# One more gathered column by one-token transfers, and the weight diagonals made by VectorE

### What is the reference?

```python
scores, idx = top_k(sim, 16)                    # per half of the key
index = idx0[..., :, None] + 128 * idx1[..., None, :]
final_scores, pk_idx = top_k(score, 16)         # 16 of 256 pairs
kv_scores = softmax(final_scores)               # [b, n, 8, 16]
ind = take(index, pk_idx) + head * 16384
k = einsum('bnhk,bnhkd->bnhd', kv_scores, keys_table[ind])
v = einsum('bnhk,bnhkd->bnhd', kv_scores, values_table[ind])
# then causal attention of q over k and v, @ Wo, a second
# graph-attention layer with an MLP, and a slice-attention/SSM layer
```

### What does the change do?

Five columns instead of four come by one-token DMAs, so that 123 are gathered and the last ring group has three columns. ScalarE issues 288 of these 640 transfers and SyncE 352. VectorE makes the diagonals, a group in one instruction, from an identity kept in a PSUM bank; that bank was the second one of stage a, which now has one: VectorE searches its scores in it, without ScalarE's copy. VectorE takes over the copies of the queries and keys of stage c. Slots 0 to 2 go ahead of the carried sums. The store of the output goes behind SyncE's transfers.

```diff
+BY_ROW = 5
+RING_COLUMNS = HEADS * TOPK - BY_ROW
-BY_RING = CARRIED - 1
+BY_RING = -(-RING_COLUMNS // GROUP) - (HEADS * GROUPS - CARRIED)
-BY_ROW = GROUP
-ACT_PARTS, ACT_FIRST, ACT_ROWS = 5, 4, 4
-STORE_AFTER = 9
+ACT_PARTS, ACT_ROWS = 9, 5
+ACT_FETCHED = (0, 6, 10, 16, 32)
+SIM_SLOTS = (9, 16, 21, 26)
+CARRIED_SLOT = 2
+DIAG_SLOT = 3
+TOP_SLOT, TOP_STEP = 13, 5
+def ring_columns(n):
+    return max(0, min(GROUP, RING_COLUMNS - n * GROUP))
...
+    m.eye = m.E0[:, 0:128]
...
@@ SyncE
                 for part in range(ACT_PARTS, BY_ROW * PARTS):
                     fetch_rows(part)
-                    if do_d and part - ACT_PARTS == STORE_AFTER:
-                        store()
+            if do_d:
+                sp.wait_ge(s["d_out"], 1)
+                sp.dma_start(dram["out"][d], m.dout[:, :]).then_inc(s["d_stored"], 16)
+            if do_g:
                 sp.wait_ge(s["row_in"], 16 * LOAD * (BY_ROW * PARTS - ACT_PARTS))
@@ GpSimd
-                for k in range(GROUP):
+                for k in range(ring_columns(n)):
                     pool.indirect_dma_start(
@@ TensorE
+            def sum_carried():
                 for n in range(IN_TURN, IN_TURN + BY_RING):
                     pe.wait_ge(s["gathered"][n % RING], gathered_by(c, n))
                     sum_group(HEADS - 1, n % GROUPS, n).then_inc(s["g_carried"], 1)
+            if do_c:
+                sum_rows()
...
+                if do_c and slot == CARRIED_SLOT:
+                    sum_carried()
@@ ScalarE
-                for k in range(GROUP):
-                    at = h * TOPK + r * GROUP + k
-                    last = act.activation(m.diag[:, before % DIAGS, k, :], m.ident[:, :], ACT.Copy,
-                                          scale=m.w_g[:, at:at + 1])
-                last.then_inc(s["g_diag"], 1)
...
+            if do_g and do_c:
+                act.wait_ge(s["row_used"], 1)
             for slot in range(SLOTS):
                 if do_g:
-                    diagonals(slot)
-                    fetch_rows(slot)
+                    fetch_rows(*fetched(slot))
+                if do_c and slot == DIAG_SLOT:
+                    act.wait_ge(s["g_carried"], BY_RING)
+                    copy(m.kv_c[:, HEADS - 1, :], m.G0[:, 0:ROW]).then_inc(s["hand_kv"], 1)
@@ VectorE
+            def diagonals(slot):
+                if slot == DIAG_SLOT:
+                    groups = range((slot - G_LAG + DIAG_AHEAD) // 2 + 1)
+                else:
+                    n, second = divmod(slot - G_LAG + DIAG_AHEAD, 2)
+                    groups = (n,) if slot > DIAG_SLOT and not second and n < HEADS * GROUPS else ()
+                for n in groups:
+                    if n == 0:
+                        dve.wait_ge(s["hand_w"], 1)
+                    if n >= DIAGS:
+                        dve.wait_ge(s["g_pe_used"], n - DIAGS + 1)
+                    elif do_c:
+                        dve.wait_ge(s["g_carried"], min(n + 1, BY_RING))
+                    at = n * GROUP
+                    dve.tensor_tensor(m.diag[:, n % DIAGS, :, :], over(m.eye, 128, GROUP, 128, 1),
+                                      over(m.w_g[:, at:at + GROUP], 128, GROUP, 128, 2), ALU.mult)\
+                        .then_inc(s["g_diag"], 1)
...
+                for first, at, ready, out in ((1, s["c_q_ps"], s["c_q"], m.cq), (3, s["c_k_ps"], s["c_k"], m.ck)):
+                    if k in (first, first + 1):
+                        half = k - first
+                        dve.wait_ge(at, half + 1)
+                        dve.tensor_copy(out[:, 4 * half:4 * half + 4, :], heads4((m.C0, m.C1)[half]))\
+                            .then_inc(ready, 1)
```

More of the change, by code:

```diff
@@ L294, in lay_out_memory @@
     for_name = lambda name: ctx.enter_context(nc.psum_tensor(name, [128, 512], F32))
-    m.A0, m.A1, m.G0 = for_name("A0"), for_name("A1"), for_name("G0")
+    m.A0, m.E0, m.G0 = for_name("A0"), for_name("E0"), for_name("G0")
+    m.eye = m.E0[:, 0:128]
     m.C0, m.C1 = for_name("C0"), for_name("C1")
@@ L361, in gathered_by @@
     def gathered_by(graph, n):
-        per_turn = HEADS * GROUPS // RING - (1 if n % RING == RING - 1 else 0)
-        return (graph * per_turn + n // RING + 1) * (16 * GROUP)
+        per_turn = sum(ring_columns(i) for i in range(n % RING, HEADS * GROUPS, RING))
+        so_far = sum(ring_columns(i) for i in range(n % RING, n + 1, RING))
+        return (graph * per_turn + so_far) * 16
     c_at = {(9 * k) // 4: k for k in range(26)}
@@ L395, in fetch_rows @@
                         .then_inc(s["row_in"], 16)
-            def store():
-                sp.wait_ge(s["d_out"], 1)
-                sp.dma_start(dram["out"][d], m.dout[:, :]).then_inc(s["d_stored"], 16)
             if do_g:
@@ L405, in _ @@
                     fetch_rows(part)
-                    if do_d and part - ACT_PARTS == STORE_AFTER:
-                        store()
+            if do_d:
+                sp.wait_ge(s["d_out"], 1)
+                sp.dma_start(dram["out"][d], m.dout[:, :]).then_inc(s["d_stored"], 16)
+            if do_g:
                 sp.wait_ge(s["row_in"], 16 * LOAD * (BY_ROW * PARTS - ACT_PARTS))
-            elif do_d:
-                store()
             if do_d:
@@ L460, in stage_a @@
                     pe.wait_ge(s["a_hTa"], 1)
-                    pe.matmul(m.A1[:, :], m.ahT[:, :], m.ahTa[:, :, :], start=True, stop=True).then_inc(s["a_scores"], 1)
+                    pe.matmul(m.A0[:, :], m.ahT[:, :], m.ahTa[:, :, :], start=True, stop=True).then_inc(s["a_scores"], 1)
                 if slot == 5:
@@ L466, in stage_a @@
                     pe.wait_ge(s["a_pT"], 1)
-                    pe.matmul(m.A1[:, 0:128], m.apT[:, :], m.ah[:, :], start=True, stop=True).then_inc(s["a_o"], 1)
+                    pe.matmul(m.A0[:, 0:128], m.apT[:, :], m.ah[:, :], start=True, stop=True).then_inc(s["a_o"], 1)
                 if slot == 8:
@@ L470, in stage_a @@
                     transpose(m.A0[:, 0:128], m.ah[:, :], 128).then_inc(s["a_h2T_ps"], 1)
-                if 9 <= slot < 13:
-                    k = slot - 9
+                if slot in SIM_SLOTS:
+                    k = SIM_SLOTS.index(slot)
                     if fold and k == 0:
@@ L476, in stage_a @@
                     pe.wait_ge(s["a_h2T"], 1)
-                    if k >= 2:
-                        pe.wait_ge(s["a_sims"], k - 1)
-                    pe.matmul((m.A1, m.A0)[k % 2][:, :], m.hand_a[:, 1, :], m.wsim[:, 512 * k:512 * (k + 1)],
+                    if k > 0:
+                        pe.wait_ge(s["a_sims"], k)
+                    pe.matmul(m.A0[:, :], m.hand_a[:, 1, :], m.wsim[:, 512 * k:512 * (k + 1)],
                               start=True, stop=True).then_inc(s["a_sim_ps"], 1)
@@ L489, in sum_group @@
                 closes = r == (GROUPS - 2 if h == HEADS - 1 else GROUPS - 1)
-                for k in range(GROUP):
+                for k in range(ring_columns(n)):
                     last = pe.matmul(m.G0[:, 0:ROW], m.diag[:, groups_before(h, r) % DIAGS, k, :],
                                      m.ring[:, n % RING, k, :],
-                                     start=(opens and k == 0), stop=(closes and k == GROUP - 1))
+                                     start=(opens and k == 0), stop=(closes and k == ring_columns(n) - 1))
                 return last
@@ L704, in sum_rows @@
                 for column in range(BY_ROW):
-                    last = pe.matmul(m.G0[:, 0:ROW], m.diag[:, (HEADS * GROUPS - 1) % DIAGS, column, :],
+                    group, k = divmod(RING_COLUMNS + column, GROUP)
+                    last = pe.matmul(m.G0[:, 0:ROW], m.diag[:, group % DIAGS, k, :],
                                      m.rows[:, column, :], start=(column == 0), stop=False)
                 last.then_inc(s["row_used"], 1)
-            if do_c:
-                sum_rows()
+            def sum_carried():
                 for n in range(IN_TURN, IN_TURN + BY_RING):
@@ L788, in stage_a @@
                     copy(m.hand_a[:, 1, :], m.A0[:, 0:128]).then_inc(s["a_h2T"], 1)
[L789 to L792, removed]
                 if slot == FINAL + HEADS // 2 * FINAL_SLOTS + 1:
@@ L814, in _ @@
-            found = []
[L816 to L828, removed]
+            found = []
@@ new lines, in fetched, with fetch_rows @@
+            def fetched(slot):
+                steps_of = len(ACT_FETCHED) - 1
+                at = [ACT_FETCHED[min(i, steps_of)] + ACT_ROWS * max(0, i - steps_of) for i in (slot, slot + 1)]
+                return [min(i, ACT_PARTS * LOAD) for i in at]
+            def fetch_rows(first, end):
+                for i in range(first, end):
+                    column, token = divmod(i, 128)
+                    if i % LOAD == 0:
+                        loads, found[:] = nc.values_load_multi_w_load_instructions(
+                            m.row_idx[column:column + 1, token:token + LOAD], engines=[mybir.EngineType.Activation],
```

(63 more changed lines are left out.)

### What did one profiled run look like?

How to read it: one execution, slowest core, us unless ns; L and a number is a source line. 1 busy time by engine, 2 the same in 40 slices (tenths; PEclk the granted TensorE clock), 3 DMA queues, 4 the chain that set the end, 5 groups by cost and what they waited for, 6 DMA issues and landing times. The chain is left out here.

```text
span 10244.2 us, 214164 instructions
## 1 busy us (share of the span) xinstructions
PE 7765.3 (76%) x39808; PEld 6157.3 (60%) x39808; DVE 5680.4 (55%) x35406; ACT 5411.8 (53%) x16589; POOL 7578.8 (74%) x7955
## 2 busy tenths in 40 slices
PE   4777777777777777777777777777777777777777
PEld 3555666666666666566665666666666666666655
DVE  5555555556555555555565555555555655555552
ACT  2555555555555555555555555555555555555554
POOL 5777777777777777777777777777777777777773
PEclk7888888888888888888888888888888888888887
DMA  3333333333333333333333333333333333333331
GB/s 106 110 110 110 110 111 109 110 110 109 111 110 110 110 110 110 110 110 110 110 110 110 110 110 110 110 110 111 110 110 110 109 110 110 110 110 110 109 110 47
DMA packets 485121, 1109.84 MB, mean 108 GB/s; under 512 B 164032, under 2 KB 229568, under 8 KB 483584
## 3 DMA queue, kind: packets, MB, share of 16 engines
q0 software_dynamic: 380928, 1040.70, 34.9%
q1 hardware_dynamic: 82368, 47.44, 1.6%
q10 hardware_dynamic: 20480, 10.53, 0.4%
HBM read 1093.81 MB, written 4.19 MB: 107 GB/s over the span
## 5 line engine op out<-in xcount | busy, mean ns | idle before, releaser
L419 POOL DMA_INDIRECT ring<-table,idx_g x7144 | 6824.1, 955 | 2218.2 <-issue 2138.4
L491 PE MATMUL G<-ring,diag 128*128 128x256 f32 x15872 | 4437.8, 432 | 892.7 <-DMA ring<-table,idx_g 570.4
L491 PEld LDWEIGHTS G<-ring,diag 128*128 128x128 f32 x15872 | 3321.2, 218 | 1708.8 <-DMA ring<-table,idx_g 673.1
L810 ACT ACTIVATE diag<-ident,w_g 128x128 f32<-128x128 f32 x8192 | 2582.9, 390 | 1083.4 <-PE G L491 944.1
L1129 DVE SCALAR_TENSOR_TENSOR junk<-iota,posf,ci 128x54 f32<-128x54 f32 x7680 | 1561.2, 269 | 11.2
L419 POOL DMA_INDIRECT ring<-table,idx_l x768 | 726.6, 946 | 234.2 <-issue 213.4
L1129 DVE DVE_READ_ACCUMULATOR junk<-iota,posf,ci 128x1 f32 x7680 | 600.5, 78 | 0.0
L705 PE MATMUL G<-rows,diag 128*128 128x256 f32 x512 | 237.6, 645 | 477.2 <-PEq L1390 477.2
L1046 DVE FIND_INDEX8 topi<-top,sims 128x8 uint32<-128x128 f32 x2048 | 554.0, 280 | 0.0
L845 ACT ACTIVATE catt<-catt,cnm 128x128 f32<-128x128 f32 x1024 | 395.8, 388 | 182.5 <-DVE cnm L1218 180.1
L1043 DVE MAX8 top<-sims 128x8 f32<-128x128 f32 x2048 | 483.2, 275 | 8.8 <-ACT sims L756 6.4
(11 more groups left out here) (253 smaller groups left out, 12109.7 us busy)
## 6 DMA issues: line engine op xcount, KB each, us to landing
rows<-table SPq DMA_DIRECT2D x22528, 1.0 KB
rows<-table ACTq DMA_DIRECT2D x10240, 1.0 KB
ring<-table,idx_g POOLq DMA_INDIRECT x7144
ring<-table,idx_l POOLq DMA_INDIRECT x768
params_sb<-params SPq DMA_DIRECT2D x1, 6010.0 KB, 17.7
ax<-x SPq DMA_DIRECT2D x64, 64.0 KB
aadj<-adj SPq DMA_DIRECT2D x64, 64.0 KB
cadj<-adj SPq DMA_DIRECT2D x64, 64.0 KB
```

Source lines behind the costliest of these rows:

```text
L419: pool.indirect_dma_start(out=m.ring[:, n % RING, k, :], out_offset=None, in_=dram["table"], in_offset=bass.IndirectOffsetOnAxis(ap=column ...
L491: last = pe.matmul(m.G0[:, 0:ROW], m.diag[:, groups_before(h, r) % DIAGS, k, :], m.ring[:, n % RING, k, :], start=(opens and k == 0), stop ...
L810: last = act.activation(m.diag[:, before % DIAGS, k, :], m.ident[:, :], ACT.Copy, scale=m.w_g[:, at:at + 1])
```

### How long did it take before?

| | |
|---|---|
| median of 3 runs | 10278.98 us (10243.25 to 10279.44) |
| profiled execution, its span | 10245.9 us, 10244.2 us |
| mean granted clock of TensorE | 0.856 |
| PE, PEld (matmul, weight load) busy | 7765.3 us (76%), 6157.3 us (60%) |
| DVE (VectorE) busy | 5680.4 us (55%) |
| ACT (ScalarE) busy | 5411.8 us (53%) |
| POOL (GpSimd) busy | 7578.8 us (74%) |
| DMA engines, mean | 108 GB/s |

### What was expected?

GpSimd's gathers were taken to bound the kernel from end to end. From the median of 10,279 us came off 81 for the removed column and a little more for the profiled execution's 10,246: 10,185 us, range 10,130 to 10,290.

### Did it help?

The kernel needs nearly the same time, 0.24% less.

The kernel after takes 10,246.3 us (median of 7 runs, 10,241.1 to 10,254.0), the kernel before 10,276.8 us in the same series (10,243.3 to 10,279.4). The ratio is 0.9976, with a 95% interval of 0.9966 to 0.9986: 0.24% less time, where 0.9% was forecast. The profiled executions show less than that, 10,244.2 us of span before and 10,243.0 us after, because the one of before lies at the lower end of its runs.

What follows compares the result with a forecast made beforehand.

Steps and rivals of the forecast that it cites:

- GpSimd bounds the kernel "from end to end": GpSimd's gathers: busy and idle times fill 10,003 of the 10,244 us span, with no pause between turns, 0.30 us as usual.
- the store would only make SyncE's queue smoother: Output store, now last in SyncE's queue: only a smoother queue, with no time gain of its own given.
- a column is worth 1.26 us a turn, 81 us: GpSimd's gathers: 124 become 123 a turn, over 64 turns 81 us less, if nothing else bounds the turn.
- ScalarE would come out about as full as before: ScalarE: 128 more row transfers add some 44 us a turn, lost diagonals save 40, besides eight copies; issue and arithmetic overlap.
- VectorE's work grows by 22 us for the diagonals: VectorE: 32 products of 128x512 with one PSUM operand, at 692 ns, add 22 us a turn.
- the 87 of the forecast: VectorE's busy time before the change: 5680 us in all, put at 87 us a turn.
- the 9.2 us in which VectorE stood idle at the end of a turn was slack: VectorE at the turn's end: its 9.2 us idle shrink but should not vanish, as early slots start sooner.
- The other side: GpSimd's gathers: 32 diagonals slow one each by 0.14 us, 4.5 us a turn, ending near 10,480 us; slower had chance 0.13.

### Why was the prediction wrong?

The main cause: the removed column's time was given back because ScalarE's issue of the extra one-token transfers made VectorE late, which had more work of its own by then, so that VectorE came last to the barrier and GpSimd had to wait for its copy of the indices. With half of ScalarE's issues and the same rows moved, the kernel took 10,155.8 us, 0.9911 of before, against 0.9976 for the change. It takes both: with all 288 issues, but 64 of VectorE's 120 lookups left out (12.0 us a turn), the kernel took 10,150.9 us, 0.9899, and with the diagonals on VectorE, but four such columns and 160 issues, GpSimd waited in one turn only. The small gain that was left is as large as that of the moved store: that move alone gave 0.9972. No run puts the store back in the whole change, so that the one gain is the other is argued and not shown.

- **That GpSimd bounds the kernel "from end to end" and does not pause between turns.** Too strong: it was read from one turn that showed the usual gap of 0.30 us. Over the span GpSimd had waited for VectorE's copy of the indices 32 times before the change. SyncE set that moment: it arrived last at the barrier in 62 of 64 turns.
- **That the store would only make SyncE's queue smoother.** Here lies a gain as large as that of the whole change. SyncE's queue had waited 681.9 us in all for the output, with 32 row transfers behind the store. With nothing but the store moved, the kernel before went from 10,254.2 to 10,226.3 us.
- **That a column is worth 1.26 us a turn, 81 us.** About right in size, where nothing else comes last: with four columns and the rest of the change the ratio was 0.9974, with five and half the issues 0.9911, a difference of 0.63%, some 65 us. Most of what is missing lies in the gathers: the large group of 7,144 took 6830.1 us with five and 6815.9 with four, 14 us more. In the change itself the forecast gain went into the wait: the gap ahead of a turn's first gather grew from 0.70 to 1.60 us.
- **That ScalarE would come out about as full as before, as its issue and its arithmetic overlap.** This is the step that failed. Counted in microseconds the issue nearly weighs up: 128 transfers of 0.30 to 0.34 us are 38 to 44 us, the diagonals were 40. The sum left out the loads of the addresses into registers, nine a turn instead of five at a median of 2.2 us each; but they stayed at nine with half the issues, so they did not decide. The overlap did: the diagonals had been work that ran beside the queue, while a run of transfers keeps ScalarE from taking the next instruction. The timeline of the kernel after shows it (start, us, engine, [idle before]):

```profile
5100.00 2.74 ACTq L825 DMA_DIRECT2D rows<-table  x8
5102.79 0.29 ACT L774 ACTIVATE arstd<-amv,eps 128x1 f32<-128x1 f32 x1 [6.55 <-issue]
...
5106.16 3.93 ACTq L825 DMA_DIRECT2D rows<-table  x13
```

  Here ScalarE's arithmetic stands idle for 6.55 us, the end of it behind eight transfers, though all of its engine's busy time is 26% of the span. Over the span the waits that ended in nothing but issue are long:

```profile
ACT crstd L774 <- issue: 654.2, 189, 8.4
ACT arstd L774 <- issue: 572.9, 125, 8.5
ACT kv_g L770 <- issue: 460.3, 107, 17.5
```

  Before, the largest such waits of ScalarE were 500.1 us at the start of the turns and 170.3 us elsewhere. With half the issues the first two fell to 332.7 and 276.9 us. The last of the three, 27.7 us with half the issues, holds TensorE's sums: TensorE waited 581.3 us for that copy after, 256.3 before and 326.1 with half the issues. `arstd` holds VectorE, which waited 319.7 us for it after and 148.5 with half the issues. The Trainium skill, in "DMA: Bandwidth & Descriptors", section "Issuing engines are not separate DMA queues", says that starting DMAs from several engines only saves the sequencer's time to start them, and calls that usually small beside the transfer. The first half agrees with these runs, where only the number of issues mattered. The second doesn't fit here: 288 issues of 0.30 to 0.34 us are 86 to 98 us of a turn of 156, while the packets of this queue took 0.8% of 16 engines' span by the profile, an estimated 0.07 us for each of 18,432 transfers.
- **That VectorE's work grows by 22 us for the diagonals.** Right: 683 ns each, 21.9 us a turn, and its busy time went from 5680.4 to 7120.0 us, from 89 to 111 us a turn (5680.4 / 64 is 89, not the 87 of the forecast).
- **That the 9.2 us in which VectorE stood idle at the end of a turn was slack.** Only about half of it was. After the change VectorE is last at the barrier and still idle for 4.7 us there: the barrier, the clearing of the semaphores and the way back to the loop's first instruction cost that much after the last arrival. The room was some 4.5 us, and VectorE used it up. It is no fault of VectorE's arithmetic alone: with four columns and the same arithmetic (7106.2 us) GpSimd waited in one turn only.
- **The other side, that the diagonals slow the gathers by 0.14 us each.** It did not come: the mean gather of the large group went from 955 to 957 ns with 2,048 such products added. The Trainium skill, in "SBUF — State Buffer", section "Who interferes with whom", says that a VectorE instruction with at most one input in SBUF, outside the two-port modes, does not contend with GpSimd. The trace agrees, within those 2 ns.

What stays open is how much issue ScalarE bears before the delay reaches the end of the turn, with VectorE's work as it is. At 160 and 144 issues it does not, at 288 it does. Short copies in the place of 144 issues did no harm, but they added only 31 us a turn to ScalarE's busy time where the issues had taken 43 to 49. Open, too, is what the whole change would take without the moved store. After the change SyncE comes 5.1 us ahead of VectorE on average, and the move alone had brought it forward by 11.5 us; so by this estimate it would be last again.

### What carries over to other kernels?

An engine that has a free share is not free to issue: count its queue's time in the places where another engine waits for its next result, and look at what its waits called "issue" hold up. Where engines meet at a barrier each turn, find who arrives last in every turn and what the handover itself costs, before an idle stretch there is taken for slack. When a change has several parts, price the ones that look like housekeeping, too: here the moved store alone gave as much as the whole change.

### What was not expected of the hardware?

A one-token transfer that writes the same row to two partitions was issued in 243 ns where one row took 214 ns, so the second row cost 29 ns of issue time. And GpSimd passes the barrier while gathers that it issued ahead of it are still to run: in the turn shown, it passed the barrier at 5247.4 us and three gathers of the old turn still started at 5248.12, 5249.38 and 5250.62 us, which hides most of a handover of 4.7 us.
